# Keys and values of the second attention computed during routing, earlier weight requests, and a four-group query pipeline

### What is the reference?

```python
def moe(x, router_w, router_b, W1, b1, W2, b2, W3, b3):      # layer 0, 8 experts, 2 of them per token
    topv, topi = jax.lax.top_k(x @ router_w + router_b, 2)
    topw = jax.nn.softmax(topv, axis=-1)
    comb = jnp.einsum('bsk,bske->bse', topw, jax.nn.one_hot(topi, 8))
    h1 = jnp.einsum('bsd,edf->ebsf', x, W1) + b1[:, None, None, :]
    h2 = jnp.einsum('bsd,edf->ebsf', x, W2) + b2[:, None, None, :]
    eo = jnp.einsum('ebsf,efd->ebsd', h2 * jax.nn.silu(h1), W3) + b3[:, None, None, :]
    return jnp.einsum('bse,ebsd->bsd', comb, eo)

def _L1_xattn_ref(Q, K, V, ...):                             # Q = layernorm(x), K = V = ctx_1024
    q, k, v = Q @ Wq.T + bq, K @ Wk.T + bk, V @ Wv.T + bv    # 16 heads of 16
    attn = softmax(q k / sqrt(16))
    return (attn v).reshape(b, l, 256) @ Wo.T + bo
```

### What does the change do?

The 24 projections of K (8 units of 512 columns) and V (16 units of 256 columns) become a list of units. The first 9 are put between the matmuls of `route`, 7 ahead of the first expert tile, and 12 V units stay behind the experts. ScalarE empties all of them; the bias of V goes through the output product into the bias of the output. K^T takes the place of the context rows, which are loaded again in a later block. `route` requests the first expert weights as soon as the expert of each tile is known; the addition to X moves into the block of the expert tiles, where some buffers now lie in Z. Combination, norm, turning and queries of layer 1 become one block over four groups of four token blocks. In the last feed-forward one product (`WB`) gets a buffer of its own, with the wait that the old place needed taken out.

The diff, cut to its core:

```diff
         def l1_tiles():
-            for name, shape in (("V", [P, B, NH, DH + 1]), ("KT", [P, KD, T]),
-                                ("BC", [P, 2, KD]),
-                                ("BR", [P, 2, D])):
+            for name, shape in (("V", [P, B, NH, DH + 1]), ("BC", [P, 2, KD]), ("WKV", [P, KD, 2 * D])):
                 l1[name] = sb_in(carried, f"l1a_{name}", shape)
-
-        def l1_keys_values(combine):
-
+            l1["KT"] = CTX.rearrange("p b d -> p (b d)").rearrange("p (k t) -> p k t", k=KD)
+
+        class KeysValues:
+
+
+            UNITS = ([("k", 0), ("v", 0), ("k", 1), ("k", 2), ("k", 3), ("k", 4), ("v", 1), ("v", 2), ("v", 3),
+                      ("k", 5), ("k", 6), ("k", 7)] + [("v", b) for b in range(4, B)])
+            LOGITS, RANKS, TABLE, EXPERTS, BEHIND = (0, 2), (2, 6), (6, 9), (9, 16), 16
...
+            def bank(self, u):
+                return PS[:, 4 + u % 4, :]
+
+            def pe(self, pe, lo, hi):
+                for u in range(lo, hi):
+                    what, n = self.UNITS[u]
+                    if u - self.lo >= 4:
+                        pe.wait_ge(self.s_out, u - self.lo - 3)
+                    for k in range(KD):
+                        if what == "k":
+                            block, c = n // KD, n % KD
+                            ins = nc.tensor.matmul(self.bank(u), l1["WKV"][:, k, c * P:(c + 1) * P],
+                                                   CTXT[:, k, block * BANK:(block + 1) * BANK],
+                                                   start=(k == 0), stop=(k == KD - 1))
+                        else:
+                            ins = nc.tensor.matmul(self.bank(u)[:, 0:D], CTXT[:, k, n * S:(n + 1) * S],
+                                                   l1["WKV"][:, k, D:2 * D], start=(k == 0), stop=(k == KD - 1))
+                    ins.then_inc(self.s_full, 1)
+
+            def act(self, act, lo, hi):
+                for u in range(lo, hi):
+                    what, n = self.UNITS[u]
+                    act.wait_ge(self.s_full, u - self.lo + 1)
+                    if what == "k":
+                        block, c = n // KD, n % KD
+                        ins = nc.scalar.activation(l1["KT"][:, c, block * BANK:(block + 1) * BANK], self.bank(u),
+                                                   ACT.Identity, bias=l1["BC"][:, 1, c:c + 1])
+                    else:
+                        ins = nc.scalar.copy(l1["V"][:, n, :, 0:DH],
+                                             self.bank(u)[:, 0:D].rearrange("p (h e) -> p h e", e=DH))
+                    ins.then_inc(self.s_out, 1)
...
+        def l1_queries(QT, WO, BO):
...
+                GA = sb_in(c, "l1a_GA", [P, B, 2, D])
...
+                with nc.Block() as block:
+                    @block.sync
+                    def _(sp):
+                        by_block = YT[0:2 * T, :].rearrange("(k b p) d -> p b k d", k=2, p=P)
+                        for i in range(B // 2):
+                            for b in range(2 * i, 2 * i + 2):
+                                sp.dma_start(GA[:, b, :, :], by_block[:, b, :, :]).then_inc(s_g[i], 16)
+                            if i == 1:
+                                for tile, array in ((WQ[:, :, :], I["l1_wq_t"].rearrange("(k p) n -> p k n", p=P)),
+                                                    (WO[:, :, :], I["l1_wo_t"].rearrange("(k p) n -> p k n", p=P)),
+                                                    (BV[:, :, :], I["l1_bv_cols"]), (BO[:, :], I["l1_bo_rows"])):
+                                    sp.dma_start(tile, array).then_inc(s_w, 16)
+
+                    @block.vector
+                    def _(dve):
+                        ch = Chain(dve, s_st)
+
+                        def add(b, k):
+                            if k == 0:
+                                dve.wait_ge(s_g[b // 2], 32)
+                            else:
+                                dve.wait_ge(s_c1, b + 1)
+                            nc.vector.scalar_tensor_tensor(out=X[:, b, :], in0=GA[:, b, k, :], scalar=W12[:, k, b:b + 1],
+                                                           in1=X[:, b, :], op0=ALU.mult,
+                                                           op1=ALU.add).then_inc(s_c2 if k else s_c1, 1)
...
+                        def scales(g):
+                            dve.wait_ge(s_xst, GB * (g + 1))
+                            row_scales(ch, s_var, GB * g, GB * (g + 1))
+
+                        def factors(g):
+                            row_factors(dve, ch, s_sd, g + 1, s_ok, GB * g, GB * (g + 1))
+
+                        for i in range(B // 2):
+                            for b in (2 * i, 2 * i + 1):
+                                add(b, 0)
+                            if i >= 1:
+                                for b in (2 * i - 2, 2 * i - 1):
+                                    x_stats(b)
+                            if i >= 2 and i % 2 == 0:
+                                scales(i // 2 - 1)
+                            for b in (2 * i, 2 * i + 1):
+                                add(b, 1)
+                            if i >= 2 and i % 2 == 0:
+                                factors(i // 2 - 1)
+                        for b in (B - 2, B - 1):
+                            x_stats(b)
+                        scales(GR - 1)
+                        factors(GR - 1)
+                        dve.wait_ge(s_bv, 1)
+                        dve.wait_ge(s_w, 64)
+                        nc.vector.tensor_tensor(BO[:, :], PS[:, 6, 0:D], BO[:, :], ALU.add).then_inc(s_bo, 1)
+
+                    @block.scalar
+                    def _(act):
+                        def deviation(g):
+                            act.wait_ge(s_var, g + 1)
+                            part = slice(GB * g, GB * (g + 1))
+                            nc.scalar.activation(SMALL[:, 1, part], SMALL[:, 0, part], ACT.Sqrt).then_inc(s_sd, 1)
+
+                        def normalise(g):
+                            act.wait_ge(s_ok, g + 1)
+                            for b in range(GB * g, GB * (g + 1)):
+                                nc.scalar.activation(Z[:, b, :], X[:, b, :], ACT.Identity, bias=SMALL[:, 2, b:b + 1],
+                                                     scale=RSTD[:, b:b + 1]).then_inc(s_z, 1)
...
+                        def columns(g):
...
+                        def queries(g):
...
+                        kv.act(act, kv.lo, kv.hi)
+                        for g in range(GR):
+                            deviation(g)
+                            normalise(g)
+                            if g >= 1:
+                                queries(g - 1)
+                            columns(g)
+                        queries(GR - 1)
+
+                    @block.tensor
+                    def _(pe):
+                        kv.pe(pe, kv.lo, kv.hi)
+                        kv.end(pe)
+                        for g in range(GR):
+                            for i in (2 * g, 2 * g + 1):
+                                pe.wait_ge(s_z, 2 * i + 2)
+                                if i >= 4:
+                                    pe.wait_ge(s_zt, i - 3)
+                                for k in range(KD):
+                                    for j in range(2):
+                                        ins = nc.tensor.transpose(pair_bank(i % 4, F32)[:, k, j, :],
+                                                                  Z[:, 2 * i + j, k * P:(k + 1) * P], IDENT)
+                                ins.then_inc(s_tr, 1)
...
+                            pe.wait_ge(s_zt, 2 * g + 2)
+                            if g == 0:
+                                pe.wait_ge(s_w, 64)
+                            for k in range(KD):
+                                if g >= 1:
+                                    pe.wait_ge(s_qt, KD * (g - 1) + k + 1)
+                                for j in range(KD):
+                                    ins = nc.tensor.matmul(qb(k), WQ[:, j, k * P:(k + 1) * P],
+                                                           ZT[:, j, g * BANK:(g + 1) * BANK],
+                                                           start=(j == 0), stop=(j == KD - 1))
+                                ins.then_inc(s_q, 1)
+                        for k in range(KD):
+                            ins = nc.tensor.matmul(PS[:, 6, 0:D], BV[:, k, :], WO[:, k, :],
+                                                   start=(k == 0), stop=(k == KD - 1))
+                        ins.then_inc(s_bv, 1)
...
                 with ExitStack() as c2:
                     QT = sb_in(c2, "l1a_QT", [P, KD, T])
-                    with ExitStack() as c3:
-                        W = sb_in(c3, "l1a_WQ", [P, KD, D])
-                        layernorm("l1a_ln", have_stats=True, turned=True, loads=[
-                            (W[:, :, :], I["l1_wq_t"].rearrange("(k p) n -> p k n", p=P)),
```

(136 more changed lines are left out.)

30 lines of the change are left out of this document (17 added, 13 removed).

### Where does the old version spend its time?

How to read it: one execution, slowest core, us unless ns; L and a number is a source line. 1 busy time by engine, 2 the same in 40 slices (tenths; PEclk the granted TensorE clock), 3 DMA queues, 4 the chain that set the end, 5 groups by cost and what they waited for, 6 DMA issues and landing times. The chain is left out here.

```text
span 1833.7 us, 31460 instructions
## 1 busy us (share of the span) xinstructions
PE 1463.2 (80%) x10097; PEld 1281.1 (70%) x10114; DVE 1183.3 (65%) x2584; ACT 895.6 (49%) x1915; POOL 751.0 (41%) x797
## 2 busy tenths in 40 slices
PE   1699983799999999579996679999676935463898
PEld 0457773799999999346786679989675822243787
DVE  6356645588878887257656658888472447777444
ACT  4244441677777777135542346666324416454242
POOL 2222201466666666203212138778401930135244
PEclk8899985899999999799987789999898977785699
DMA  4000002556565563310002126666320010001001
GB/s 162 1 1 1 1 10 83 219 209 235 187 239 200 219 229 131 93 39 1 1 1 81 70 87 203 209 200 209 101 70 27 1 50 0 1 29 54 1 12 35
DMA packets 60158, 169.74 MB, mean 93 GB/s; under 512 B 11728, under 2 KB 40912, under 8 KB 50848
## 3 DMA queue, kind: packets, MB, share of 16 engines
q1 hardware_dynamic: 51232, 144.40, 22.8%
q0 software_dynamic: 8832, 24.13, 4.2%
HBM read 150.16 MB, written 18.35 MB: 92 GB/s over the span
## 5 line engine op out<-in xcount | busy, mean ns | idle before, releaser
L1468 POOL TENSOR_TENSOR l0m_e_DL<-l0m_e_DN,l0m_e_DH 128x256 fp32r<-128x256 f32 x184 | 185.4, 1015 | 119.1 <-ACT l0m_e_DH L1321 74.1
L1268 PE MATMUL PS<-l0m_e_CH,l0m_e_UH 128*128 128x256 f32 x736 | 210.9, 287 | 1.5 <-DVE l0m_e_CL L1398 1.5
L1268 PE MATMUL PS<-l0m_e_CH,l0m_e_UL 128*128 128x256 f32 x736 | 209.2, 284 | 0.0
L1268 PE MATMUL PS<-l0m_e_CL,l0m_e_UH 128*128 128x256 f32 x736 | 209.1, 284 | 0.0
L1370 DVE TENSOR_TENSOR l0m_e_UL<-l0m_e_U,l0m_e_UH 128x512 fp32r<-128x512 f32 x184 | 146.7, 798 | 5.7 <-ACT l0m_e_UH L1312 5.6
L1268 PEld LDWEIGHTS PS<-l0m_e_CH,l0m_e_UH 128*128 128x128 f32 x736 | 142.2, 193 | 1.9 <-ACT l0m_e_UH L1312 1.9
L1268 PEld LDWEIGHTS PS<-l0m_e_CL,l0m_e_UH 128*128 128x128 f32 x736 | 142.1, 193 | 0.0
L1268 PEld LDWEIGHTS PS<-l0m_e_CH,l0m_e_UL 128*128 128x128 f32 x736 | 141.9, 193 | 0.0
L1382 DVE SCALAR_TENSOR_TENSOR l0m_e_HR<-PS,l0m_e_BU,l0m_e_SG 128x256 f32<-128x256 f32 x184 | 88.8, 483 | 75.2 <-ACT l0m_e_SG L1329 72.4
L1329 ACT ACTIVATE l0m_e_SG<-PS,l0m_e_BU 128x256 f32<-128x256 f32 x184 | 87.5, 475 | 85.7 <-PE PS L1268 73.6
L1312 ACT CAST l0m_e_UH<-l0m_e_U 128x512 fp32r<-128x512 f32 x184 | 112.8, 614 | 13.9 <-DMA l0m_e_BU<-in_l_b 13.9
(11 more groups left out here) (515 smaller groups left out, 4695.5 us busy)
## 6 DMA issues: line engine op xcount, KB each, us to landing
l0m_e_U<-in_l_up SPq DMA_DIRECT2D x23, 2048.0 KB
l0m_e_DN<-in_l_down SPq DMA_DIRECT2D x23, 1024.0 KB
l1m_e_U<-in_l_up SPq DMA_DIRECT2D x23, 1024.0 KB
l1m_e_DN<-in_l_down SPq DMA_DIRECT2D x23, 512.0 KB, 3.9
l0m_c_GA<-results_by_choice SPq DMA_DIRECT2D x16, 256.0 KB, 3.7
l1m_c_GA<-results_by_choice SPq DMA_DIRECT2D x16, 256.0 KB, 3.0
l0m_e_BD<-in_l_b_rows SPq DMA_DIRECT2D x23, 128.0 KB
X<-in_x SPq DMA_DIRECT2D x4, 512.0 KB, 5.9
```

The lines of the kernel that those rows point to most:

```text
L1268: ins = nc.tensor.matmul(hb(f)[:, a * SLOTS:(a + 1) * SLOTS], w[:, f % RING, k, a, :], x[:, j, k, :], start=(p == 0), stop=(p == len(passe ...
L1468: nc.gpsimd.tensor_tensor(DL[:, f % RING, :], DN[:, j, f, :], DH[:, f % RING, :].bitcast(F32), ALU.subtract).then_inc(s_dl, 1)
```

### How long did it take before?

| what | value |
|---|---|
| time, median of 3 runs | 1835.18 us (1834.2 to 1836.62) |
| the profiled execution's own time | 1835.47 us |
| its span in the profile | 1833.7 us |
| mean granted TensorE clock | 0.887 of full |
| TensorE matmul busy | 1463.2 us, 80% of the span |
| VectorE busy | 1183.3 us, 65% |
| ScalarE busy | 895.6 us, 49% |
| GpSimd busy | 751.0 us, 41% |

### Did it help?

New time over old: 0.9841, so faster.

| what | before | after |
|---|---|---|
| time, median | 1835.9 us (1834.2 to 1839.33, 4 runs) | 1807.6 us (1800.54 to 1830.43, 4 runs) |
| ratio after/before | | 0.9841, 95% interval 0.9815 to 0.9868 |
| profiled execution, its span | 1835.47, 1833.7 us | 1800.54, 1798.7 us |
| mean granted TensorE clock | 0.887 | 0.898 |
| TensorE matmul busy | 1463.2 us, 80% | 1462.2 us, 81% |

The run of 1830.43 us was disturbed: it counts in the median, which is 1805.93 us without it, and not in the ratio. TensorE is busy for as long as before; what shrank, over the whole span, is the time in which it waited (370.5 to 336.5 us). Going through the two profiles by checkpoints shows where. Each line is the start of the same operation in both, in us from the start of the span; the last column is the running difference.

The account below looks back on a forecast made before the run. The prediction took TensorE to set the first block of the seam. Savings of 25 us at the seam, 6 at the first expert tile and 4 in the last feed-forward sum to 35 us: 1800 us, range 1790 to 1813.

Parts of the forecast that it names:

- main term: Seam between last expert tile and second attention: 65.65 us of waiting blocks become 40.5 us, 25 us less.
- The 7.6 us: Seam: a quarter of the old matmul time at the mixed clock, more when it starts cold.
- the 13 us: Seam: time into the block until ScalarE issues the first group's square root, behind 12 remaining V units.
- the predicted wait: Seam: VectorE's first group waits for a square root that ScalarE issues only behind the remaining V units.
- The equal steps of 6 us: Seam: four groups follow at about 6 us, ScalarE, VectorE and TensorE handing over to one another, 24 us.
- The gain of 6 us: First expert tile: earlier requests and the dropped block save about 9 us; with 7 units ahead, about 6 stay.
- the right wait: Last feed-forward: a copy waits 4.01 us for a subtraction it no longer needs; removal saves about 4 us.
- The other side: Routing and first tile delayed 15 us each at low clock, groups serialise like old blocks: 1845 us; slower 0.03.

Follow-up runs that it names:

- the second measurement: The changed kernel with no edit, measured again against the kernel before, beside the version with the old last feed-forward put back: 1802.09 us, ratio 0.983.

### Why was the prediction right in its direction and its main term, and what it missed?

**Main cause.** The change is faster by 28.3 us (1835.9 to 1807.6 us, ratio 0.9841) mainly because 16 of the 24 K and V units, three quarters of their columns, left the seam between the expert tiles and the second attention, where TensorE was the limit, for places ahead of the experts: nine into the routing, between matmuls where TensorE stood idle, and seven ahead of the first tile, where it had waited 17.82 us for rows. The seam fell from 65.7 to 41.4 us, counted from the opening of its first block. With the whole change but all 24 units put back behind the experts, the stretch from the last expert tile to the attention took 74.9 us, not 56.3, and the kernel 1817.71 us; its ratio of 0.9917 against 0.983 and 0.9841 for the change makes the moved units worth 14 to 16 us. The second cause is the last feed-forward: its new buffer alone, in the kernel before, gave 1822.56 against 1833.23 us.

**The seam: right in size, half right in its cause.** Predicted were 13 us to the first group's square root, 24 us of groups and 3.5 us of last queries, 40.5 us in all. Measured were 12.2 us to the square root, 24.0 us from there to the last queries (772.64 to 796.60), 3.7 us of queries and 1.6 us of bias addition, 41.4 us. The prediction speaks of 12 V units and half of the work left in the seam; 8 units and a quarter of the columns are left. The 7.6 us that it used for them are that quarter, so its sum isn't hurt (they took 9.82 us at a clock of 0.74). It had the square root wait for ScalarE's copies of the V units. The table load did come 0.02 us after the copy of the last unit, but what released the square root was VectorE's variance, 0.60 us behind the load, and 1.05 to 2.19 us behind it in four other profiles with this seam. VectorE had waited 1.92 us for gathered expert results before it. Two chains ended almost together, so that the 13 us came out is in part luck. With all 24 units there, the predicted wait held: VectorE waited 19.11 us for the square root. The table load took 1.28 us; the Trainium skill, "ScalarE: Activation LUTs", section "What ACT_TABLE_LOAD costs", gives about 1283 ns, and the trace agrees. The equal steps of 6 us were only right in sum: they were 5.4, 7.5 and 5.4 us, the long one from queries at the low clock (6.35 us instead of 3.70).

**The first expert tile: missed.** The prediction said that earlier weight requests and a dropped block save about 9 us, and that 6 stay with seven units ahead of the tile. Instead the stretch from the router to the first expert product grew from 55.6 us to 59.7 and 56.8 us in two profiles of the change. The failed step is that only TensorE's units were counted as put ahead of the tile. The addition to X, 4.48 us on VectorE, had run in a block of its own while rows were on their way; now it stands in VectorE's order behind two subtractions that wait for ScalarE, which is busy with the units' copies. It starts at 326.75 instead of 314.29 us. ScalarE's rounding of the tile's columns then waits 5.31 us for it, because buffers of that stage were moved into Z, which the addition reads, and the first product waits 7.16 us for VectorE instead of 1.49. With the addition put ahead of those subtractions, the first product's wait was 1.98 us and the stretch 51.6 us, 4 us better than before the change (about 3 us of it by a better clock in the units); with no units there at all it was 49.5 us. The gain of 6 us was therefore there for the earlier requests, and was given back by the order on VectorE and ScalarE and by the units. A part of 2 us also went to a table load that the units' copies pushed behind them in the routing (VectorE's wait for the exponential rose from 0.28 to 2.26 us).

**The last feed-forward: the right wait, its worth too small.** The prediction counted the 4.01 us of the wait. Alone, that part gave a ratio of 0.9944 (0.9922 to 0.9966), about 10 us. On top of the rest of the change it was worth 12.4 us on one chip (1814.49 to 1802.09 us), of which 4.9 us lie in this stage of the two profiles; a comparison of two separate measurements showed nothing (1807.5 and 1807.6 us). The term left out is TensorE's clock behind the wait. That it has a price, apart from the wait, is shown by the wait kept and filled: with nine products put into it whose results nothing reads, so that the units started no earlier, the ratio was 0.9959 (0.994 to 0.9978). How much each has isn't settled: the two intervals overlap, and the profiles scatter. In one pair 55 matmuls took 16.52 us at a granted clock of 0.50 before, and 54 took 8.40 us at 1.00 after (0.43 and 0.23 us from one of 512 columns to the next). But in the 8 us from the first unit on, the clock was 0.50, 0.76 and 0.81 in three profiles with the wait, 1.00 with the wait filled, and 1.00, 0.87, 0.82, 0.74 and 0.50 in five without it. The Trainium skill, "TensorE: Matmul & The Clock Gate", section "HAM oscillation — how this bites in real kernels", describes how waits between groups of matmuls set the clock back to 1.2 GHz. The profile of the kernel before doesn't show that here: the clock was at 0.50 from 1674.70 to 1689.40 us, ahead of the wait, and it stayed there behind it. The profile without the wait that had 0.50 over 16 us of busy TensorE doesn't follow from this wait either.

**The sum.** Predicted were 25 + 6 + 4 = 35 us and 1800 us. Going by the two profiles, the seam gave 24.3 us, the first tile took 4.1, the last feed-forward gave 13.2, the attention took 2.4, 3.6 us were scatter ahead of the router and 0.3 us lie in the stages between; that makes the 35 us of the profiled execution, which was the fastest of its four runs. The medians differ by 28.3 us, and by 29.9 us in the second measurement. So two errors of opposite sign, 7 to 10 us too much at the first tile and 6 to 9 us too little at the end, nearly cancelled, which is luck. The 2.4 us of the attention (126.6 us before, 128.5 to 129.3 in the changed kernels) weren't predicted. The granted clock over that stretch was 0.98 in the three profiles with the old seam and 0.94 to 0.97 in the six with the new one; why is open.

**The other side.** The way to a slower kernel that the prediction named was 15 us each in the routing and at the first tile, and groups as slow as the old blocks. The first was there in kind (1 to 4 us over the whole stretch), the second wasn't.

### What carries over to other kernels?

Work that filled TensorE's idle time here was not free on the engine that empties it. Before moving such work, follow the order on each in-order engine behind the place where it goes in, and ask which short operation on the critical path (a rounding, a table load, an addition) will now stand behind it. Follow the buffers too: a buffer that moves into a place still being read brings a wait with it. Moving an operation out of a block of its own into the next one changes its place in the engine's order; put it ahead of whatever waits for another engine. Price a wait on TensorE with the clock of the work behind it as well as with its own length, and read that clock from several executions over the same stretch of work: here single profiles of one place gave anything from 0.50 to 1.00.

### What did the runs show of the hardware?

- Behind a wait of 3.66 us, TensorE ran 55 matmuls without a break, and the granted clock stayed at 0.50 through all 16.52 us. In another profile, without that wait, 16 us of matmuls were granted 0.50 as well. In two others, behind a wait of 4.13 us, the first 8 us of units were granted 0.76 and 0.81 and the next 8 us 1.00. In the first two, being busy didn't bring the clock back within the stretch.
- Nine products without use, put into the wait of 3.66 us, went with a clock of 1.00 in the 8 us of units behind it and made the whole kernel faster (ratio 0.9959, 0.994 to 0.9978), though TensorE did more work.
- The change's own code differed by several us between executions: 1807.6 and 1802.09 us as medians, and the stretch from the router to the first expert product 59.7 and 56.8 us in its two profiles, with the same wait of 7.16 us in both. The 12 matmuls of the K units ahead of the first tile took 8.46 us in one kernel and 5.39 us in another with the same code there.
